# Start of a fused attention and FFN layer: order of the first loads, depth of the norm pipeline, place of the first FFN units

## The edit

The first weight slots and token tiles are loaded in turn: the load of token tile 1 is issued once weight slot 0 has landed, and so on to tile 4; only four slots are issued at the start, slot 4 when tile 6 has landed. Two buffers (`early`) in room that group 0's and 1's attention uses later hold slots 0 and 1, which makes eight buffers. Statistics run two tiles ahead of the transposes instead of one, the value matmuls of a tile wait for the two halves of `xn` one after the other, and a square root of a constant stands at the start of ScalarE. One gate and one up unit of FFN chunk 0 stand after the transposes of the last two tiles, their other halves behind the last tile; the `q` and `k` units of stage 0 follow without FFN units between them, and chunk 1 comes behind them.

```diff
@@ -50,8 +50,18 @@
     if st == 0:
         for tt in range(NT):
+            out.append(("t", 0, tt))
+            if tt >= NT - 2:
+                out.append((("g", "u")[tt - NT + 2], 0, 0))
             out.extend([("v", 0, tt), ("v", 1, tt)])
-    if st < NG:
+        out.extend([("g", 0, 1), ("u", 0, 1)])
+        for i in range(2):
+            out.extend([("q", st, i), ("q", st, i + 2)])
+        for i in range(3):
+            out.extend([("k", st, i), ("k", st, i + 3)])
+        del halves[0:2]
+    elif st < NG:
         for i in range(2):
             out.extend([("q", st, i), ("q", st, i + 2)])
...
@@ -66,7 +76,7 @@
     return out
-WEIGHT = {"q": 8, "k": 6, "v": 4, "g": 8, "u": 8}
+WEIGHT = {"t": 0, "q": 8, "k": 6, "v": 4, "g": 8, "u": 8}
 NST = len(CHUNKS)
...
@@ -132,6 +145,13 @@
 NSLOT = len(SLOTS)
+def buffer_of(i):
+    return (i, 1) if i < 2 else (2 + (i - 2) % NSLOT_RING, (i - 2) // NSLOT_RING + 1)
 Q_RANGE = [(0, 512), (512, 512)]
 K_RANGE = [(0, 384), (384, 384), (768, 384)]
...
@@ -210,7 +232,11 @@
     v_t = [sb(f"v_t{i}", [128, NT, 256], BF16, at) for i in range(2)]
     v_lo = [sb(f"v_lo{i}", [128, NT, 256], BF16, at) for i in range(2)]
+    early_at = [at[0] - NT * 512, at[0]]
     v_up = [sb(f"v_up{i}", [128, NT, 256], BF16, at) for i in range(2)]
+    early = [nc.alloc_sbuf_tensor_at(f"early{i}", [128, 2048], BF16, offset=o)
+             for i, o in enumerate(early_at)]
     x1s = [sb(f"x1s{i}", [128, 512], F32, at) for i in range(2)]
     tA = sb("tA", [128, 512], F32, at)
     tB = sb("tB", [128, 512], F32, at)
...
@@ -228,6 +254,8 @@
     att_end = at[0]
     assert att_end <= nc.sbuf_usable_end, (att_end, nc.sbuf_usable_end)
+    buffers = early + ring
     at = [xn_at]
     o_sb = sb("o_sb", [128, 16, TOK], BF16, at)
...
@@ -260,13 +288,14 @@
+        s_one = sem("s_one")
-        s_w = [sem(f"s_w{i}") for i in range(NSLOT_RING)]
+        s_w = [sem(f"s_w{i}") for i in range(2 + NSLOT_RING)]
...
@@ -302,15 +331,17 @@
         @block.sync
         def _(s):
-            for tt in range(4):
-                s.dma_start(out=u_tok[tt][:],
-                            in_=d_u[tt * 128:(tt + 1) * 128, :]).then_inc(s_u[tt], 16)
-            s.dma_start(out=vb[0][:], in_=d_vb[0:1, :].broadcast_to([128, 256])).then_inc(s_vb[0], 16)
-            s.dma_start(out=vb[1][:], in_=d_vb[1:2, :].broadcast_to([128, 256])).then_inc(s_vb[1], 16)
-            for tt in range(4, NT):
-                s.wait_ge(s_xn, tt - 3)
+            for tt in range(NT):
+                if 1 <= tt <= 4:
+                    s.wait_ge(s_w[tt - 1], 16)
+                if tt >= 4:
+                    s.wait_ge(s_xn, tt - 3)
                 s.dma_start(out=u_tok[tt % 4][:],
                             in_=d_u[tt * 128:(tt + 1) * 128, :]).then_inc(s_u[tt % 4], 16)
+                if tt < 2:
+                    s.dma_start(out=vb[tt][:], in_=d_vb[tt:tt + 1, :].broadcast_to([128, 256])
+                                ).then_inc(s_vb[tt], 16)
             s.dma_start(out=b_qk[:], in_=d_bqk).then_inc(s_tab, 16)
             s.dma_start(out=cos_t[:], in_=d_cos).then_inc(s_tab, 16)
             s.dma_start(out=sin_t[:], in_=d_sin).then_inc(s_tab, 16)
...
@@ -387,16 +418,19 @@
         @block.gpsimd
         def _(g):
             g.dma_start(out=id_bf[:], in_=d_id).then_inc(s_id, 16)
-            for i in range(NSLOT_RING):
-                g.dma_start(out=ring[i][:], in_=d_w[i]).then_inc(s_w[i], 16)
+            for i in range(4):
+                g.dma_start(out=buffers[i][:], in_=d_w[i]).then_inc(s_w[i], 16)
             g.memset(q_pad[0][:], 0.0).then_inc(s_z, 1)
             g.memset(q_pad[1][:], 0.0).then_inc(s_z, 1)
             g.dma_start(out=d_snk_bf, in_=d_snk_n).then_inc(s_snk, 16)
             g.dma_start(out=snk_t[:], in_=d_snk_t).then_inc(s_snk, 16)
-            for i in range(NSLOT_RING, NSLOT):
-                g.wait_ge(s_mm, SLOT_END[i - NSLOT_RING])
-                g.dma_start(out=ring[i % NSLOT_RING][:], in_=d_w[i]
-                            ).then_inc(s_w[i % NSLOT_RING], 16)
+            g.wait_ge(s_u[6 % 4], 32)
+            for i in range(4, NSLOT):
+                b, held = buffer_of(i)
+                if held > 1:
+                    g.wait_ge(s_mm, SLOT_END[i - NSLOT_RING])
+                g.dma_start(out=buffers[b][:], in_=d_w[i]).then_inc(s_w[b], 16)
         @block.tensor
...
@@ -405,11 +439,12 @@
             def weights(kind, x, part):
                 i = SLOT[(kind, x, part)]
-                t.wait_ge(s_w[i % NSLOT_RING], 16 * (i // NSLOT_RING + 1))
-                return ring[i % NSLOT_RING]
+                b, held = buffer_of(i)
+                t.wait_ge(s_w[b], 16 * held)
+                return buffers[b]
             def held(kind, x, part):
-                return ring[SLOT[(kind, x, part)] % NSLOT_RING]
+                return buffers[buffer_of(SLOT[(kind, x, part)])[0]]
             def bank_of(n):
                 if n >= 4:
...
@@ -420,6 +455,8 @@
                 wa, wb = (weights if tt == 0 else held)("v", x, 0), (weights if tt == 0 else held)("v", x, 1)
                 p = bank_of(UNIT[("v", x, tt)])
                 for kc in range(16):
+                    if x == 0 and kc % 8 == 0:
+                        t.wait_ge(s_x1 if kc else s_x0, tt + 1)
                     w = wa if kc < 8 else wb
                     ins = t.matmul(p[:, 0:256], xn[:, kc, tt * 128:(tt + 1) * 128],
                                    w[:, (kc % 8) * 256:(kc % 8 + 1) * 256],
...
@@ -480,22 +517,20 @@
             for st in range(NST):
                 for k, (kind, x, i) in enumerate(stage_units(st)):
+                    if kind == "t":
+                        t.wait_ge(s_xn, i + 1)
+                        for hb in range(2):
+                            m = 2 * i + hb
+                            if i >= 2:
+                                t.wait_ge(s_x0 if hb == 0 else s_x1, i - 1)
+                            for kc in range(8):
+                                col = (hb * 8 + kc) * 128
+                                ins = t.transpose(ps_tr[m % 4][:, kc, :],
+                                                  xn_tok[i % 2][:, col:col + 128], id_bf[:])
+                            ins.then_inc(s_tr, 1)
+                        continue
                     n = UNIT[(kind, x, i)]
                     if kind == "v":
-                        if st == 0 and x == 0:
-                            t.wait_ge(s_xn, i + 1)
-                            for hb in range(2):
-                                m = 2 * i + hb
-                                if i >= 2:
-                                    t.wait_ge(s_x0 if hb == 0 else s_x1, i - 1)
-                                for kc in range(8):
-                                    col = (hb * 8 + kc) * 128
-                                    ins = t.transpose(ps_tr[m % 4][:, kc, :],
-                                                      xn_tok[i % 2][:, col:col + 128], id_bf[:])
-                                ins.then_inc(s_tr, 1)
-                            t.wait_ge(s_x0, i + 1)
-                            t.wait_ge(s_x1, i + 1)
                         values(x, i)
                     elif kind == "q":
                         w = (weights if i % 2 == 0 else held)("q", x, i // 2)
...
@@ -548,6 +583,8 @@
         @block.vector
         def _(v):
+            v.memset(one[:], 1.0).then_inc(s_one, 1)
             def statistics(tt):
                 v.wait_ge(s_u[tt % 4], 16 * (tt // 4 + 1))
                 if tt >= 2:
...
@@ -652,22 +689,22 @@
             statistics(0)
             reciprocal_deviation(0)
-            for tt in range(NT):
-                first_half(tt)
-                if tt + 1 < NT:
-                    statistics(tt + 1)
-                    reciprocal_deviation(tt + 1)
-                if tt >= 1:
-                    evict_values(0, tt - 1)
-                    evict_values(1, tt - 1)
-            evict_values(0, NT - 1)
-            evict_values(1, NT - 1)
-            v.wait_ge(s_tab, 80)
+            statistics(1)
+            reciprocal_deviation(1)
+            tables = False
             for st in range(NST):
                 for k, (kind, x, i) in enumerate(stage_units(st)):
-                    if kind == "v" and st >= 1:
+                    if kind == "t":
+                        first_half(i)
+                        if i + 2 < NT:
+                            statistics(i + 2)
+                            reciprocal_deviation(i + 2)
+                    elif kind == "v":
                         evict_values(x, i)
                     elif kind == "q" and i >= 2 or kind == "k" and i >= 3:
+                        if not tables:
+                            v.wait_ge(s_tab, 80)
+                            tables = True
                         rotate(kind, x, i)
                     elif kind == "g" and st <= NG:
                         gate(x, i)
...
@@ -768,17 +805,25 @@
```

(26 more changed lines are left out.)

## The program it belongs to

```python
xn = _layernorm(x, axis=-1)
s = _L0_attn_ref(xn, Wqkv, bqkv, Wo, bo, sinks)   # rope, 64-wide blocks, band of 3 blocks, softmax with 16 sinks
g = _silu(_L0_ffn_ref(xn, w_gate_up, w_down))     # (silu(gate) * up) @ w_down.T, 2048 -> 8192 -> 2048
x = x + s * g
```

## Where the time went without the edit

| | |
|---|---|
| time, median of 3 runs | 1984.4 us (1984.24 to 1985.87) |
| time of the profiled execution | 1984.27 us |
| its span on the slowest core | 1982.7 us (cores: 1975.1 to 1982.7) |
| TensorE (PE) busy | 1907.1 us, 96% of the span |
| VectorE (DVE) busy | 511.2 us, 26% |
| ScalarE (ACT) busy | 388.7 us, 20% |
| TensorE in the chain that ended last | 89% |
| TensorE busy, 0 to 100 us | 50.55 us (sum of ten stretches of 10 us) |
| TensorE busy, 100 to 160 us | 59.76 us |
| granted TensorE clock, 60 to 70 and 90 to 100 us | 0.83 (1.00 in the other stretches up to 200 us) |

### Profiler output for the unedited kernel

The page is one execution under the profiler, slowest core; times in us unless marked ns, Lnnn a source line. Parts: engine busy times, 40 slices in busy tenths (PEclk is TensorE's granted clock), DMA queues, the critical chain, the costliest instruction groups (busy, mean ns, idle before and its releaser), DMA issues.

```text
span 1982.7 us, 28943 instructions; the slowest of 8 cores (1975.1 to 1982.7 us)
## 1 busy us (share of the span) xinstructions
PE 1907.1 (96%) x10768; PEld 985.8 (50%) x10768; DVE 511.2 (26%) x1527; ACT 388.7 (20%) x998; POOL 144.0 (7%) x265
## 2 busy tenths in 40 slices
PE   3699999999999999999999999999999999999999
PEld 2544556565665656544444444444444444444444
DVE  3534454545555454411010000101001010000101
ACT  2411434434343443520000000000000000000000
POOL 2000000000000000000000000000000000000000
PEclk9999999999999999999999999999999999999999
DMA  9276443453745445354444444444565555555551
GB/s 220 75 130 105 85 80 76 86 101 64 131 77 100 76 86 111 69 101 75 75 77 80 77 75 75 76 79 79 108 148 116 97 108 109 102 117 96 117 98 41
DMA packets 101943, 188.24 MB, mean 95 GB/s; under 512 B 44576, under 2 KB 54176, under 8 KB 100656
## 3 DMA queue, kind: packets, MB, share of 16 engines
q0 software_dynamic: 37184, 134.40, 40.2%
q1 hardware_dynamic: 62320, 47.81, 8.6%
q10 hardware_dynamic: 2304, 4.20, 0.6%
HBM read 294.53 MB, written 12.65 MB: 155 GB/s over the span
## 4 chain that ended last, share of the span: by engine, by line
PE 89%; DVE 4%; DVEq 3%; issue 2%; DMA 2%; ACT 1%; POOL 0%; SPq 0%; ACTq 0%; POOLq 0%
PE bank L431 53%; PE bank L533 22%; PE bank L543 6%; PE bank L424 4%; DMA w<-w_slots 2%; PE ps_t L460 1%; DVEq L603 1%; DVE x1s L600 1%; DVE tA L599 1%; ACT xn_tok L706 1%; DVE xr L605 1%; DVEq L648 1%; DVE stats L556 1%; DVE sm L641 0%; PE ps_s L451 0%
## 5 line engine op out<-in xcount | busy, mean ns | idle before, releaser
L431 PE MATMUL bank<-xn,w 128*128 128x512 bf16 (+1 forms) x5376 | 1136.8, 372 | 0.2 <-DMA w<-w_slots 0.2
L431 PEld LDWEIGHTS bank<-xn,w 128*128 128x128 bf16 x5376 | 520.7, 98 | 572.3 <-issue 0.7
L533 PE MATMUL bank<-h_hi,w 128*128 128x512 bf16 x1312 | 288.4, 379 | 0.0
L398 POOL DMA_DIRECT2D w<-w_slots x250 | 132.1, 530 | 1792.8 <-PE bank L431 1119.7
L533 PEld LDWEIGHTS bank<-h_hi,w 128*128 128x128 bf16 x1312 | 128.2, 98 | 155.0
L625 DVE TENSOR_TENSOR h_hi<-tg,bank 128x512 bf16<-128x512 f32 x82 | 56.4, 688 | 511.4 <-PE bank L431 511.4
L533 PE MATMUL bank<-h_lo,w 128*128 128x512 bf16 x736 | 164.1, 379 | 1.3 <-DVE h_hi L625 1.3
L424 PE MATMUL bank<-w,xn 128*128 128x256 bf16 x1152 | 137.9, 281 | 25.8 <-DMA w<-w_slots 14.7
L689 DVE SCALAR_TENSOR_TENSOR ob<-bank,bo_sb,tg 128x512 f32<-128x512 f32 x32 | 24.0, 751 | 505.8 <-PE bank L543 505.8
L735 ACT ACTIVATE tg<-bank 128x512 f32<-128x512 f32 x82 | 49.0, 597 | 506.4 <-PE bank L431 506.4
L424 PEld LDWEIGHTS bank<-w,xn 128*128 128x128 bf16 x1152 | 113.9, 100 | 43.4 <-issue 27.8
(11 more groups left out here) (58 smaller groups left out, 943.0 us busy)
## 6 DMA issues: line engine op xcount, KB each, us to landing
w<-w_slots POOLq DMA_DIRECT2D x256, 512.0 KB, 5.2
u_tok<-u_ext SPq DMA_DIRECT2D x9, 1024.0 KB, 9.0
ut<-u_t SPq DMA_DIRECT2D x32, 256.0 KB, 4.6
out_t<-ob SPq DMA_DIRECT2D x32, 256.0 KB, 2.8
k_c<-xr SPq DMA_DIRECT2D x192, 24.0 KB, 1.9
q_pad<-xr SPq DMA_DIRECT2D x128, 32.0 KB, 2.6
o_scr<-o_buf ACTq DMA_DIRECT2D x16, 256.0 KB, 4.9
o_sb<-o_scr SPq DMA_DIRECT2D x1, 4096.0 KB, 26.5
```

Of the source, the lines that this page charges most:

```text
L398: g.dma_start(out=ring[i % NSLOT_RING][:], in_=d_w[i]).then_inc(s_w[i % NSLOT_RING], 16)
L431: ins = t.matmul(p[:, 0:ln], w[:, kc * 128:(kc + 1) * 128], xn[:, kc, lo:lo + ln], start=(kc == 0), stop=(kc == 15))
L533: ins = t.matmul(pg[hf][:], w[:, ic * 128:(ic + 1) * 128], hid(s * 16 + ic)[:, hf * 512:(hf + 1) * 512], start=(s == 0 and ic == 0), stop= ...
```

## On the chip

Faster: a run takes 1.3% less time than it did.

The changed kernel takes 1960.4 us (1959.72 to 1960.53 in three executions) against 1985.1 us before (median of 4, 1984.24 to 1986.96): a ratio of 0.9871, 95% interval 0.9854 to 0.9889, so 24.7 us less. In some executions one die or both ran at a lower clock throughout; they are left out of every number here.

A forecast was written before the change was run, and what follows sets the result against it. The prediction took the head before the query projections as the bound: 31 + 3.6 + 8 x 5.6 = 79.4 us against 99.9, 20.5 saved, less 2.5, about 18. It forecast 1966 us, 8 times in 10 between 1959 and 1975 us.

The forecast's parts named there:

- Time saved in the head was to reach the end nearly whole: First 100 us: TensorE runs almost without a gap afterwards, so time saved there should reach the end nearly whole.
- put at 31 us instead of 34.1: Loads in the head: the fourth value block, behind about eight loads of about 3.9 us per 1 MB, lands at 31 us.
- 3.6 us for its matmuls: Head sum: 3.6 us added after the fourth block's landing at 31 us, before the eight tiles.
- VectorE was to pace the tiles at 5.6 us: Tiles in the head: VectorE's 4.6 us from copy to normalisation plus two value evictions of 0.47 us each, 5.6 us.
- moved, not added: Last tiles of the head: the two FFN units there are moved, not added, and left out of the sum.
- 44.8 us: Tiles in the head: the sum's term 8 x 5.6 us for eight tiles, FFN units left out.
- 2.5 us were taken back: Query and key ranges without FFN work between crowd rotations and relay DMAs, some tiles may get a lower clock: 2.5 us lost.
- 20.5: Head, FFN units left out: 79.4 us against 99.9, so 20.5 us saved before anything is taken back.
- The forecast of 18 us: Whole kernel: about 18 us saved, what remains of 20.5 us after taking back 2.5 us.

## Afterwards

### Why the prediction was right, and where its terms were off

It forecast 1966 us, between 1959 and 1975 us; 1960.4 us came out, near the lower end. The main cause of the gain is the norm pipeline: with statistics two tiles ahead TensorE no longer waits for a tile to pass VectorE and ScalarE, and a tile takes 5.06 us instead of 7.7. With the statistics one tile ahead again and all else changed the tile went back to 7.7 us and the kernel to 1975.3 us (ratio to the kernel before 0.9942 instead of 0.9871); with the old order of the loads, one wait for both halves of `xn` and the old FFN order, so with little but the pipeline left (the two early buffers stayed), it took 1972.2 us (0.9924). About 15 of the 25 us are this part by the last of these times. Two smaller parts follow. The FFN placement is worth about 7 us: with the units back among queries and keys the kernel took 1966.4 to 1970.5 us (0.9908), of which 6.6 us were found in the first 160 us of its trace. Separate waits for the two halves of `xn` are worth about 5 us, an estimate: in two kernels with the old FFN order, one with the separate waits and one without, the tiles behind the first took 41.7 and 46.8 us (their load orders differ too). The shares overlap and need not add up exactly. The load order is worth 1.4 us by the ratios, which is within their intervals (old order: 1962.6 us, 0.9878).

Step by step (the head is the stretch up to the query projections, without the FFN units that were moved into it):

- Time saved in the head was to reach the end nearly whole: right. The head ended 99.75 - (82.98 - 6.9) = 23.7 us earlier (6.9 us are the two moved units), the span shrank by 23.8 us.
- The values of the first tile wait for four weight loads; the last of these blocks was put at 31 us instead of 34.1, with 3.6 us for its matmuls behind it, so that the next tile would start at 34.6 us: too early by 2.4 us. This is the step that failed. The transposes of tile 1 start at 36.95 us, and at 37.47 before. The weights did come earlier, even earlier than forecast: the token load that waits for the fourth was issued at 26.39 us, and no wait of TensorE for one is left in the head. But the token tiles came later: the second was issued at 13.13 us and landed before 25.98 us, and VectorE held tile 0's copy until the statistics of that second tile were done (29.79 us). I summed loads as if only the last weight mattered and did not follow the second token tile. When tile 0's copy was put first, the copy of tile 1 waited for the third token tile in the same way, until 37.28 us, and the kernel was not faster (1962.9 to 1964.8 us). So the interleaving traded waits for weights against waits for tokens.
- VectorE was to pace the tiles at 5.6 us: right engine, too slow by 0.5 us. VectorE's round is 5.06 us. I took 4.64 us from its copy to ScalarE's start, in which 0.24 us are ScalarE's hand-over (VectorE turned to its evictions at 50.74 us, ScalarE started at 50.98), and 0.94 us for two evictions that together take 0.75 us, 0.66 us of it before the next copy starts.
- The FFN units among the last tiles were called moved, not added: true, but I gave their place no gain. The last two tiles have no statistics ahead of them, and with the FFN unit in the gap they cost 4.39 us each. Together with the pace that makes 39.1 us for eight tiles instead of 44.8 us, 5.7 us better than forecast.
- 2.5 us were taken back for crowded rotations and relays and for a lower clock: neither came. The wait for relayed queries at the first scores, 1.5 us before, is gone, since chunk 1's FFN units now stand between the last key projection and the scores; with the units back among queries and keys it was 2.6 us. And the granted clock stays at 1.00 in the head. The 1.5 us did not reach the end: the changed kernel has a new wait of 1.53 us for the attention result at 1429.69 us, on this one of its eight cores.

The terms add up: 20.5 - 2.4 + 5.7 = 23.8 us, the difference of the spans, with nothing to take back in sum. The forecast of 18 us was 5.8 us short of this; that it was not further off is luck in part, since a start put too early stood against tiles and relays put too slow.

That the clock stays up is part of the pipeline's gain, about 3.3 us of it: before, the value matmuls of two tiles took 5.3 us instead of 3.65, in stretches with a granted clock of 0.83 between waits of 1.4 to 1.6 us. With little but the pipeline left it was 1.00 from 50 to 100 us, and with the statistics one tile ahead again 0.83 to 0.93 came back in stretches between 40 and 100 us. The Trainium skill, "TensorE: Matmul & The Clock Gate", section "HAM oscillation — how this bites in real kernels", describes a loop in which the wait behind each burst of matmuls sends the clock back to the lower of its two levels, every time. The traces here agree only in part: before the change the lower level showed in two of these eight tiles, not in each.

### What to carry to other kernels

When an in-order engine serves a loop whose next round starts from another engine's result, look for the chain from that result back to the engine, and put the long part (here the statistics, two tiles ahead) where nobody waits for it; then the busiest engine's own round sets the pace and can be read off its timeline. Changing the order of loads only shifted waits here, while the DMA engines were full (a share of 1.01 and 1.03 in the two windows from 10 to 30 us): check every consumer of every load, in the order in which in-order engines will ask for it. And place independent matmul work where a result has to travel (in front of the first use of relayed data), which saves the wait and the lower clock behind it (2.6 and 1.7 us here).

### What the runs showed of the hardware that I had not expected

A 1 MB token tile that was issued while weights streamed took twice as long: the second was issued at 13.13 us and its consumer started at 25.98 us, 12.9 us later, with a DMA share of 1.01 in the window from 10 to 20 us; the first, issued at 1.06 us ahead of the weights, was in use at 7.34 us, 6.3 us later. The Trainium skill, "DMA: Bandwidth & Descriptors", section "Issuing engines are not separate DMA queues", says that transfers from different issuing engines run on the same 16 DMA engines and interleave; that fits these numbers, since the tile and the weights came from two issuing engines.

With the FFN units back among queries and keys, a single wait of 2.60 us for the relayed queries was followed by 16 matmuls at 5.30 us instead of 3.62; before the change a wait of 1.55 us at the same place was not followed by a lower granted clock (1.00 in the windows from 120 to 200 us). So the price of such a wait can be two thirds more than the wait itself. Its length does not settle it: on two other cores the same kernel waited 2.29 and 2.65 us and the 16 matmuls took 3.61 us, while on a third, and on a core of the kernel with little but the pipeline left, waits of 2.12 and 1.95 us were followed by 5.30 us.
